# Layer 0 of a two-layer attention kernel: high and low keys side by side in one score product, values projected beside the keys, rotated high halves copied by the scalar engine

**Profile.** How to read it: one execution, slowest core, us unless ns; L and a number is a source line. 1 busy time by engine, 2 the same in 40 slices (tenths; PEclk the granted TensorE clock), 3 DMA queues, 4 the chain that set the end, 5 groups by cost and what they waited for, 6 DMA issues and landing times.

```text
span 1705.4 us, 26891 instructions
## 1 busy us (share of the span) xinstructions
PE 1625.7 (95%) x9066; PEld 1403.6 (82%) x9066; DVE 1162.2 (68%) x2033; ACT 792.6 (46%) x2074; POOL 660.1 (39%) x443
## 2 busy tenths in 40 slices
PE   5899999999999998988999999999999999999977
PEld 4788888888888886767889888898888988889854
DVE  7677877787777877765655556555565556655577
ACT  4455445454555444323445444454445444454432
POOL 3444435344444424744333242332424333343223
PEclk9799999999999998988999999999999999999977
DMA  5101011010111002010110111101111011111001
GB/s 188 37 25 38 25 37 49 25 37 25 37 37 37 25 13 68 13 53 29 37 52 28 51 40 38 52 28 51 40 38 52 26 52 39 39 44 34 26 1 50
DMA packets 27139, 68.93 MB, mean 40 GB/s; under 512 B 4224, under 2 KB 9920, under 8 KB 27104
## 3 DMA queue, kind: packets, MB, share of 16 engines
q1 hardware_dynamic: 26816, 68.29, 12.0%
q10 hardware_dynamic: 288, 0.20, 0.0%
HBM read 66.37 MB, written 2.10 MB: 40 GB/s over the span
## 4 chain that ended last, share of the span: by engine, by line
PE 53%; DVE 3%; POOL 3%; ACT 1%; issue 0%; DVEq 0%
PE ring L897 21%; PE ring L912 11%; PE ring L924 10%; PE ring L997 2%; PE scores L955 2%; PE turned L978 2%; PE ring L1168 1%; PE ring L999 1%; PE scores L957 1%; PE ring L1190 0%; PE ring L1243 0%; POOL prod L1865 0%; POOL PVO L1870 0%; DVE prod L1329 0%; POOL xs L1845 0%
## 5 line engine op out<-in xcount | busy, mean ns | idle before, releaser
L696 ACT ACTIVATE probs<-probs,nmax 128x128 f32<-128x128 f32 x512 | 199.0, 390 | 318.1 <-DVE nmax L1435 318.1
L1775 POOL TENSOR_TENSOR probs<-probs,rsum 128x512 f32<-128x512 f32 x128 | 131.9, 1041 | 540.8 <-DVE rsum L1445 453.4
L924 PE MATMUL ring<-wO_hi,PVO 128*128 128x512 f32 x1024 | 325.0, 392 | 0.0
L924 PEld LDWEIGHTS ring<-wO_hi,PVO 128*128 128x128 f32 x1024 | 192.8, 188 | 42.9 <-POOL wO_lo L1764 0.2
L1451 DVE TENSOR_TENSOR xs<-ring,xs 128x512 f32<-128x512 f32 x256 | 172.0, 687 | 68.9 <-PE ring L924 67.2
L924 PE MATMUL ring<-wO_lo,PVO 128*128 128x512 f32 x512 | 199.9, 390 | 0.0
L707 ACT ACTIVATE PVO<-turned 128x512 fp32r<-128x512 f32 x128 | 72.2, 590 | 180.2 <-PE turned L978 180.2
L912 PE MATMUL ring<-wKV_hi,cT_hi 128*128 128x256 f32 x512 | 149.6, 292 | 0.0
L912 PE MATMUL ring<-wKV_hi,cT_lo 128*128 128x256 f32 x512 | 145.3, 284 | 0.0
L1764 POOL TENSOR_TENSOR wO_lo<-raw,wO_hi 128x1024 fp32r<-128x1024 f32 x33 | 79.0, 2394 | 171.2 <-ACT wO_hi L646 171.2
L912 PE MATMUL ring<-wKV_lo,cT_hi 128*128 128x256 f32 x512 | 145.2, 284 | 0.0
(11 more groups left out here) (264 smaller groups left out, 4385.3 us busy)
## 6 DMA issues: line engine op xcount, KB each, us to landing
raw<-in_stream SPq DMA_DIRECT2D x111, 512.0 KB, 3.3
xs<-in_x SPq DMA_DIRECT2D x2, 1024.0 KB, 9.3
table<-in_position_bias SPq DMA_DIRECT2D x32, 64.0 KB, 1.7
out<-xs SPq DMA_DIRECT2D x8, 256.0 KB, 2.1
rot<-in_ctx_t SPq DMA_DIRECT2D x1, 512.0 KB, 7.8
prod<-in_ctx_t SPq DMA_DIRECT2D x1, 512.0 KB, 8.6
neg<-in_ctx_t SPq DMA_DIRECT2D x1, 512.0 KB, 9.0
raw<-in_ctx_t SPq DMA_DIRECT2D x1, 512.0 KB, 9.8
```

Source lines behind the costliest of these rows:

```text
L696: ins = act.activation(p, p, ACT.Exp, bias=nmax[:, u, t:t + 1], accum_out=ssum[:, u, t:t + 1])
L924: mm = pe.matmul(bank[:], OT[a][:, h, b * S:(b + 1) * S], W["O"][e][:, h * D:(h + 1) * D], start=(h == 0 and k == 0), stop=(h == 1 and k = ...
L1775: pool.tensor_tensor(p, p, rsum[:, u, :].rearrange("p (b a) -> p b a", a=1).to_broadcast([128, 4, S]), ALU.mult).then_inc(p_ready, 1)
```

**Starting point.**

| | before |
|---|---|
| time, median of 3 runs | 1706.86 us (1705.76 to 1707.17) |
| the profiled execution's own time | 1707.35 us |
| its span in the trace | 1705.4 us |
| mean granted tensor clock | 0.968 of full |
| busy: PE, PEld | 1625.7 us (95%), 1403.6 us (82%) |
| busy: DVE, ACT, POOL | 1162.2 us (68%), 792.6 us (46%), 660.1 us (39%) |
| score matmuls of layer 0 | first at 39.6 us, last at 637.7 us |
| score matmuls of layer 1 | first at 785.7 us, last at 1623.7 us |

**Task.**

```python
q = (query @ wq).reshape(bs, s, 32, 128).transpose(0, 2, 1, 3)     # query: layer-normed x
k = (key @ wk).reshape(bs, s, 8, 128).transpose(0, 2, 1, 3)        # key, value: ctx_4096
v = (value @ wv).reshape(bs, s, 8, 128).transpose(0, 2, 1, 3)
q, k = _rope(q), _rope(k)                                          # x * cos + rotated(x) * sin
scores = jnp.einsum('bhgqd,bhkd->bhgqk', qg, k) / sqrt(128)        # 4 query heads share one key head
w = jax.nn.softmax(jnp.where(mask, scores, -1e9), axis=-1)
out = jnp.einsum('bhgqk,bhkd->bhgqd', w, v)                        # then the heads joined
x = x + out @ wo
```

**Modification.** Layer 0's scores take the form that layer 1's have: for each batch one matmul of the high queries by the high and low keys together, 256 columns, into both score banks, and one of the low queries by the high keys, added to the second half. The vector engine adds mask and first half, then the second half. The second unit of a step waits until the first one's halves are added, and the first unit of the next projection goes between the two. The values are projected in step 3 of the pass before, beside the next keys and queries (those of the first pass in its steps 0 and 1, their transposes in step 2). The copy of a rotated high half goes from the vector engine to the scalar engine.

```diff
@@ -59,31 +59,37 @@
         low = [] if opening and j == 0 else [("L", (j - 1) % 4, u) for u in range(2)]
         item = {x: [] if opening and x == "O1" or closing and x[0] != "O" else [("I", x, 0)]
                 for x in ("O0", "O1", "QA", "QB", "KV")}
-        start = s[0] + m[0] + s[1] + m[1] + low + e[0] + n[0] + e[1] + n[1]
-        q = tagged("Q", (j + 1) % 4)
+        q = tagged("Q", (j + 1) % 4) if j < 3 else tagged("K", 0)
         d, a, h = ([[(x, unit[0], 0)] for unit in q] for x in "DAH")
+        head = s[0] + m[0] + low + e[0] + n[0]
+        start = head + q[0] + s[1] + m[1] + d[0] + e[1] + n[1]
         end = t[0] + t[1]
+        v, own, w = tagged("V", 0), tagged("V", 1), tagged("W", 0)
         if j == 0:
-            v = tagged("V", 0)
-            pv = [[] if opening else [("PV", 1, x)] for x in range(4)]
-            return (item["O1"] + start + q[0] + d[0] + pv[0] + pv[1] + q[1] + d[1] + a[0] + pv[2] + pv[3] + h[0]
-                    + a[1] + v[0] + h[1] + v[1] + item["QA"] + end)
+            pv, o = tagged("PV", 1, 4), tagged("O", 1, B)
+            if opening:
+                return start + q[1] + d[1] + a[0] + own[0] + h[0] + a[1] + h[1] + item["QA"] + end
+            return (item["O1"] + start + pv[0] + pv[1] + q[1] + d[1] + a[0] + pv[2] + pv[3] + h[0]
+                    + a[1] + o[0] + h[1] + o[1] + o[2] + o[3] + item["QA"] + end)
         if j == 1:
-            w = tagged("W", 0)
-            o = [[] if opening else [("O", 1, b)] for b in range(B)]
-            return (item["KV"] + start + q[0] + d[0] + w[0] + w[1] + q[1] + d[1] + a[0] + o[0] + o[1] + h[0]
-                    + a[1] + o[2] + o[3] + h[1] + o[4] + o[5] + o[6] + o[7] + end)
+            o = tagged("O", 1, B)
+            if opening:
+                return start + q[1] + d[1] + a[0] + own[1] + h[0] + a[1] + h[1] + item["KV"] + end
+            return (item["KV"] + start + w[0] + w[1] + q[1] + d[1] + a[0] + o[4] + h[0]
+                    + a[1] + o[5] + h[1] + o[6] + o[7] + end)
         o = tagged("O", 0, B)
         if j == 2:
             pv = tagged("PV", 0, 4)
-            return (item["O0"] + start + q[0] + d[0] + pv[0] + pv[1] + q[1] + d[1] + a[0] + pv[2] + pv[3] + h[0]
+            turned_values = w[0] + w[1] if opening else []
+            return (item["O0"] + start + turned_values + pv[0] + pv[1] + q[1] + d[1] + a[0] + pv[2] + pv[3] + h[0]
                     + a[1] + o[0] + h[1] + o[1] + o[2] + o[3] + end)
         if closing:
-            return start + o[4] + o[5] + o[6] + o[7] + end
-        k = tagged("K", 0)
-        kd, ka, kh = ([[(x, unit[0], 0)] for unit in k] for x in "DAH")
-        return (item["QB"] + start + k[0] + kd[0] + k[1] + kd[1] + ka[0] + kh[0] + ka[1] + kh[1]
-                + q[0] + d[0] + q[1] + d[1] + a[0] + o[4] + o[5] + h[0] + a[1] + o[6] + h[1] + o[7] + end)
+            return head + o[4] + o[5] + s[1] + m[1] + e[1] + n[1] + o[6] + o[7] + end
+        p = tagged("Q", 0)
+        pd, pa, ph = ([[(x, unit[0], 0)] for unit in p] for x in "DAH")
+        return (item["QB"] + start + q[1] + d[1] + a[0] + h[0] + a[1] + h[1]
+                + p[0] + pd[0] + p[1] + pd[1] + pa[0] + v[0] + ph[0] + pa[1] + v[1] + ph[1]
+                + o[4] + o[5] + o[6] + o[7] + end)
 
     def kind(self, i):
...
@@ -470,7 +476,10 @@
         def freed_by(layer, i, name):
 
             if name == "KV":
-                return layer.ring(i, ("V", 0, layer.v_units - 1))
+                if layer is L0 and layer.kind(i) != "first":
+
+                    return layer.ring(i, None)
+                return layer.ring(i, ("V", 1 if layer is L0 else 0, layer.v_units - 1))
             if layer.shared_kv:
                 if name == "QA":
...
@@ -677,6 +686,12 @@
                 else:
                     act.activation(destination(layer, unit)[0], as_destination(layer, unit, bank), ACT.Copy).then_inc(hi_done, 1)
 
+            def rope_high(layer, i, unit):
+
+                n = rope_count(layer, i, unit)
...
@@ -725,6 +740,8 @@
                             values_high(layer, i, unit[2])
                         elif unit[0] == "I":
                             item(i, last, unit[1])
+                        elif unit[0] == "H":
+                            rope_high(layer, i, unit[1])
                         elif layer is L1 and unit[0] == "PV":
                             share_copy(i, unit)
...
@@ -759,14 +776,18 @@
             evacuate(L0, None, L0.first[0])
             evacuate(L0, None, L0.first[1])
             rows_high(0, range(4, 5))
+            rope_high(L0, None, L0.first[0])
             rows_high(0, range(5, B))
+            rope_high(L0, None, L0.first[1])
             evacuate(L0, None, L0.first[2])
             early(L0, "QB")
             evacuate(L0, None, L0.first[3])
+            rope_high(L0, None, L0.first[2])
+            rope_high(L0, None, L0.first[3])
             attention(L0)
...
@@ -938,17 +959,12 @@
                     pe.wait_ge(ring_freed, ring_count(layer, i, unit))
                 else:
                     pe.wait_ge(ring_freed, i * len(layer.units) + (layer.loop_ring + layer.units.index(unit) + 1 - len(layer.units)))
-                if layer is L0:
-                    for t in range(4):
-                        at = (4 * u + t) * S
-                        for k, (a, b) in enumerate(PARTS):
-                            mm = pe.matmul(score[u][:, t * S:(t + 1) * S], QT[a][:, at:at + S], KT[b][:, at:at + S],
-                                           start=(k == 0), stop=(k == 2))
-                    mm.then_inc(s_filled, 1)
-                    return
                 if u == 1:
...
                     pe.wait_ge(masked_ready, layer.soft(i, j, 0))
+                elif layer is L0 and not (j == 0 and layer.kind(i) == "first"):
+
+                    pe.wait_ge(masked_ready, layer.soft(i, j, 0) - 1)
 
                 for t in range(4):
...
@@ -958,12 +974,17 @@
                                    start=False, stop=True)
                 mm.then_inc(s_filled, 1)
 
+            def turned_after(i):
+
+                return 2 if L0.kind(i) == "first" else 1
+
             def turn_values(layer, i, n):
 
 
-                pe.wait_ge(ring_freed, layer.ring(i, ("V", 0, n)))
-
-                pe.wait_ge(pt_ready, layer.soft(i, 0, n))
+                if layer.kind(i) == "first":
+                    pe.wait_ge(ring_freed, layer.ring(i, ("V", 1, n)))
+
+                pe.wait_ge(pt_ready, layer.soft(i, turned_after(i) - 1, n))
                 for t in range(4):
                     mm = pe.transpose(turned[n][:, t * S:(t + 1) * S], rows[:, n, t * S:(t + 1) * S], ident[:])
                 mm.then_inc(v_turned, 1)
@@ -971,7 +992,7 @@
             def turn_probs(layer, i, j, u):
 
                 pe.wait_ge(p_ready, layer.soft(i, j, u))
-                if layer is L0 and j == 1:
+                if layer is L0 and j == turned_after(i):
 
                     pe.wait_ge(v_ready, layer.count(i, ("W",), ("W", 0, u), 0))
...
@@ -1388,13 +1409,11 @@
                 p = prod[:, unit[2], :]
                 dve.tensor_tensor(p, p, rot[:, unit[2], :], ALU.add).then_inc(rope_sum, 1)
 
-            def rope_split(layer, i, unit):
+            def rope_low(layer, i, unit):
 
                 n = rope_count(layer, i, unit)
                 p = prod[:, unit[2], :]
-                dve.wait_ge(rope_sum, n)
                 hi, lo = destination(layer, unit)
-                dve.tensor_copy(hi, p).then_inc(rope_hi, 1)
 
                 dve.wait_ge(rope_hi, n)
...
@@ -1420,17 +1439,13 @@
                     dve.wait_ge(comb_ready, i * 4 + 2 * j + u + 1)
                 p4 = probs[:, u, :].rearrange("p (b k) -> p b k", b=4)
                 add = neg[:, 4 * u:4 * u + 4, :] if layer is L0 else comb[:, u, :].rearrange("p (b k) -> p b k", b=4)
-                if layer is L0:
-                    dve.tensor_tensor(p4, score[u].rearrange("p (b k) -> p b k", b=4), add, ALU.add).then_inc(masked_ready, 1)
-                else:
-
-                    s4 = score_both[:].rearrange("p (b e k) -> p b e k", b=4, e=2)
-                    dve.tensor_tensor(p4, s4[:, :, 0, :], add, ALU.add).then_inc(half_masked, 1)
-                    if u == 1:
-
-                        inverse_sum(layer, i, j, 0)
-                    dve.wait_ge(half_masked, i * 4 + 2 * j + u + 1)
-                    dve.tensor_tensor(p4, s4[:, :, 1, :], p4, ALU.add).then_inc(masked_ready, 1)
+                s4 = score_both[:].rearrange("p (b e k) -> p b e k", b=4, e=2)
+                dve.tensor_tensor(p4, s4[:, :, 0, :], add, ALU.add).then_inc(half_masked, 1)
+                if layer is L1 and u == 1:
+
+                    inverse_sum(layer, i, j, 0)
+                dve.wait_ge(half_masked, layer.soft(i, j, u))
+                dve.tensor_tensor(p4, s4[:, :, 1, :], p4, ALU.add).then_inc(masked_ready, 1)
                 dve.wait_ge(masked_ready, layer.soft(i, j, u))
```

(16 more changed lines are left out.)

**Estimate beforehand.** The prediction took the tensor engine to set the end in layer 0, busy 70.41 of 71 us. From 1706.9 us it took 31 saved on scores and added 8 of waits: 1684 us, between 1677 and 1695.

**Effect.** About level: a run takes 0.42% less time than it did.

The changed kernel takes 1699.18 us, median of 8 runs (1697.4 to 1703.93); the kernel before took 1707.01 us beside it (1703.78 to 1709.85). The ratio is 0.9958 with a 95% interval of 0.9944 to 0.9972. It is faster, by 8 us where 23 were forecast, and the time lies above the stated range (1677 to 1695 us).

A forecast was written before the change was run, and what follows sets the result against it.

The forecast's parts named there:

- scores in the new form save 0.48 us a unit: Layer 0's scores on the tensor engine: 0.87 us a unit instead of 1.35, over 64 units 31 us saved.
- the vector engine's work stays the same: Vector engine in layer 0: second masked adds cost 44 us, dropped casts save 46 us; its sum stays near 57 us.
- the second unit's wait for the first one's adds: Shared score banks in layer 0: a wait of about 1.5 us, under a projection that takes 2.7 us.
- new gaps of about 2 us a step: Vector engine's order: gaps behind each half's exponentials and behind the scalar copies, about 2 us a head.
- about 4 us of these gaps reach the tensor engine: Of the vector engine's new gaps in layer 0, an estimated 4 us reach the tensor engine.
- the two ends cost 4 us: First pass has less work to cover the softmax, last pass waits for its second half: 4 us more.
- The strongest way to the other side: Vector engine falls behind in every head: 1.5 us tensor wait in 32 heads, 48 us, ending at 1724; slower: chance 0.06.

**Why the prediction was right in kind and wrong in size.**

The forecast was 1684 us, made of 31 us saved on the scores and 8 us of new waits; the changed kernel took 1699.18 us where the kernel before took 1707.01.

The main cause: the score products gave the tensor engine the time that was forecast, and about two thirds of it came back as waits for the vector engine, because the vector engine's queue, with the waits that stand in it, was longer than the shortened tensor work in three of four steps of a pass (51.1 us in these three together, against 47.9). With only the second half's exponentials and their reciprocal moved behind the first two evacuations of the products with the values, and not an instruction less, the kernel took 1678.19 us instead of 1699.18.

Point by point:

- That scores in the new form save 0.48 us a unit, 31 us in all: near. A unit takes 0.91 us on average instead of 1.35, 28.5 us for 64. With one of the two adds left out, so that the matmuls had no wait left, the kernel took 1674.05 us, 33 us under before, 31.5 of them by the end of layer 0; some 0.5 us of wait in each pass before went too.
- That the vector engine's work stays the same, 44 us of adds against 46 of casts: right, 57.33 us against 57.39 in the same stretch.
- That the second unit's wait for the first one's adds hides under a projection: right in three of four steps. In step 2 the vector engine arrives late and it shows 0.50 us.
- That the vector queue gets new gaps of about 2 us a step, behind each half's exponentials and behind the scalar copies: right in size, 2.35 us in step 2 of the third pass, but they were not new, and in steps 0 to 2 none stood behind a scalar copy. In the kernel before, the same step had waits of 0.65, 1.04 and 1.81 us, and they did no harm: the vector engine was early, and had waited 1.47 us for the scores at the step's start.
- That about 4 us of these gaps reach the tensor engine in the whole kernel: this is the step that failed. It rested on a stretch of nearly a whole pass, 57 us of vector work in about 67 us, where there seems to be room. But steps 0 to 2 hold little tensor work for as much vector work: 47.9 us of tensor work without waits, 51.1 us of vector queue with its 2.4 us of waits a step. The difference, 3.2 us, came back in every pass: 19 us in the six middle passes alone, not 4 in all. Step 3, with 24.6 us, has the room that the average shows, and cannot lend it.
- That the two ends cost 4 us, the first pass for lack of cover and the last for its second half: too little, an estimated 6 us, and the first pass has no part in it. The first score starts 2.2 us later: the scalar engine's copies of the first keys wait 1.35 and 1.69 us for the vector engine's adds, and its evacuations stand behind them (with the copies back on the vector engine the first score started at 40.27 us instead of 41.82). The first pass itself takes 81.10 us (41.82 to 122.92) instead of 79.61, but it now projects the second pass's values too, 5.44 us, and saves some 3.6 us on its scores, so it loses nothing more than before. The last pass does: from the first score of its step 3 to the output products behind its last products with the values it takes 16.70 us (627.78 to 644.48) instead of 13.42 (635.24 to 648.66), in spite of the shorter scores. The transposes of its second half wait 3.47 us, and the 24 products with the values behind them take 4.44 us instead of 3.10, at a mean granted clock of 0.62 of full instead of 1.00.
- The strongest way to the other side was the mechanism that happened: the vector engine falls behind. It was given 1.5 us in each of 32 steps; it was about 1.1 us on average in three of four (3.2 us in steps 0 to 2).
- Not foreseen, and luck as far as the forecast goes: 4.2 us of the 8.5 us between the two profiled executions come behind layer 0, where the change touches nothing and the tensor engine's mean granted clock was higher after (0.98 of full against 0.97 from layer 1's first score on). In layer 0, where all 23 us were forecast, only 4.3 came.

Of the change's three parts, the shorter scores bring the gain, and each of the other two is better kept than undone. With the copies of the rotated halves put back on the vector engine the kernel took 1738.21 us, 31 us more than before. With the values put back in step 0 it took 1702.83 us, hardly less than before. What was not tried is the first pass by itself, and both cures together (the later exponentials with some further relief of the vector engine); and of the 21 us that the later exponentials gave, the share of the scalar engine's order and that of the vector engine's were not separated.

The Trainium skill, in "Perfetto Trace Analysis", section "Identifying the Most-Contended Engine", tells to find the most-contended engine by occupancy, for the tensor engine by MFU (the share of its peak arithmetic) and by the share of its weight loads. Here the weight loads name the tensor engine before and after (59.14 of 71 us after, 83%), and that alone does not show what limits after: the vector engine was busy 81% (57.33 us) and still set the pace of three steps.

**What to carry to other kernels.**

Before forecasting what a cut on the busiest engine brings, add up the next engine's queue for each stretch between two synchronisations, its waits included, and compare that with the shortened work; an average over a longer cycle hides a stretch with no room. In a queue that runs in order, an instruction that waits for a long chain holds up all behind it: put those that free a shared buffer ahead of it. When work is moved to give one stretch cover, look at the stretch that it was taken from.

**What the runs showed of the hardware.**

Two instructions of the vector engine were held while GpSimd subtracted over 1024 elements: a cast of 128 x 512 from SBUF to SBUF took 1.79 us instead of 0.42 in the run with the copies back on the vector engine, and a subtraction of two SBUF operands 2.80 us instead of 0.69, each ending within 0.6 us after GpSimd's. In the kernel before, seven of the fourteen casts of the keys took 1.40 us and seven 0.43, 0.914 on average. The Trainium skill, in "SBUF — State Buffer", section "SBUF: two separate sides", says that the vector engine and GpSimd share a pair of ports as an exclusive lock, and that a vector instruction with two SBUF inputs, or in a mode that uses both ports, waits for the whole of a GpSimd instruction that holds it. The two stretched rows agree. In the changed kernel's third pass no subtraction of a low half took more than 0.7 us, so whether such a hold strikes goes by where GpSimd's weights fall in the step. It is part of why putting back copies of 0.42 us each cost 39 us.

A float32r matmul of 256 columns took the tensor engine hardly longer than one of 128: in the kernel before, twelve score matmuls of 128 columns took 1.35 us, and twelve products with the values, of 256 columns, 1.44 us (317.22 to 318.66), all at the full granted clock. That is why putting the high and low keys side by side saves time at all.
